# Spreading the blanking of a slot table and the splitting of weights over more steps

**Profiler page.** One profiled execution on the slowest core, in us unless ns is written; L12 is line 12 of the kernel. 1 busy time (PEld: TensorE's weight loads), 2 busy tenths in 40 slices (PEclk: granted clock), 3 DMA queues, 4 the chain that ended last, 5 costly groups with the idle time before them and its releaser, 6 DMA issues. The chain is left out here.

```text
span 662.9 us, 22717 instructions
## 1 busy us (share of the span) xinstructions
PE 532.4 (80%) x8307; PEld 441.1 (67%) x8307; DVE 528.4 (80%) x1599; ACT 450.1 (68%) x1397; POOL 431.8 (65%) x852
## 2 busy tenths in 40 slices
PE   3789778999999999999999999863078887888881
PEld 1566666776776777777777777742078887887781
DVE  4789969898898998988988988956256777677771
ACT  3678776877878778788778778752056665666560
POOL 3611948888778787687687687576426566566663
PEclk9989889999999999999999999985579999999996
DMA  8978801111121121111111111110234445554320
GB/s 223 273 257 290 256 11 34 47 56 26 51 60 26 45 59 34 45 49 37 52 34 49 54 27 36 51 17 35 92 82 109 109 114 112 105 115 101 80 61 1
DMA packets 94286, 54.95 MB, mean 83 GB/s; under 512 B 48074, under 2 KB 90477, under 8 KB 94178
## 3 DMA queue, kind: packets, MB, share of 16 engines
q1 hardware_dynamic: 75882, 27.50, 18.3%
q0 software_dynamic: 5984, 13.13, 6.1%
q10 hardware_dynamic: 12312, 12.87, 5.9%
HBM read 17.78 MB, written 27.55 MB: 68 GB/s over the span
## 5 line engine op out<-in xcount | busy, mean ns | idle before, releaser
L767 ACT ACTIVATE pr<-bS,nmax 128x128 f32<-128x128 f32 x512 | 139.0, 381 | 54.5 <-DVE nmax L928 54.5
L687 POOL DMA_INDIRECT out<-ysum,rows x91 | 100.0, 1099 | 79.0 <-DVE ysum L1120 56.9
L928 DVE TENSOR_REDUCE nmax<-bS 128x4 f32<-128x512 f32 x128 | 81.7, 679 | 2.3 <-PE bS L1196 2.2
L1107 DVE CAST staged<-staged 128x512 f16<-128x512 f32 x91 | 42.7, 469 | 44.5 <-ACT staged L845 40.4
L674 POOL DMA_INDIRECT slots<-pay,slot x64 | 64.4, 1006 | 19.0 <-issue 16.9
L1225 PE MATMUL bT<-ident,pr 128*128 128x128 f32 x512 | 69.9, 279 | 7.2 <-ACT pr L767 7.2
L1109 DVE TENSOR_TENSOR staged<-staged 128x512 f16<-128x512 f32 x91 | 63.0, 692 | 3.1
L845 ACT ACTIVATE staged<-bQ,bcols 128x128 f32<-128x128 f32 x124 | 35.5, 368 | 43.8 <-PE bQ L352 43.8
L1225 PEld LDWEIGHTS bT<-ident,pr 128*128 128x128 f32 x512 | 57.6, 143 | 9.4 <-ACT pr L767 9.4
L352 PE MATMUL bQ<-staged,experts 128*128 128x128 f16 x372 | 26.6, 222 | 28.0 <-issue 20.2
L629 POOL TENSOR_SCALAR ve<-mv 128x4 f32<-128x4 f32 x15 | 3.5, 235 | 69.3 <-DVE mv L969 69.3
(11 more groups left out here) (272 smaller groups left out, 2041.9 us busy)
## 6 DMA issues: line engine op xcount, KB each, us to landing
slots<-blank ACTq DMA_DIRECT2D x5, 1496.0 KB, 6.2
rows<-slots SPq DMA_DIRECT2D x22, 264.0 KB
slots<-blank ACTq DMA_DIRECT2D x3, 1632.0 KB, 11.0
adj<-in_adj SPq DMA_DIRECT2D x32, 128.0 KB, 2.4
xs<-in_x SPq DMA_DIRECT2D x7, 512.0 KB, 6.6
staged<-slots SPq DMA_TRANSPOSE x91
out<-ysum,rows POOLq DMA_INDIRECT x91, 2.4
staged<-in_L_ffn_W SPq DMA_DIRECT2D x1, 1024.0 KB
```

The lines of the kernel that those rows point to most:

```text
L687: nc.gpsimd.indirect_dma_start(flat, bass.IndirectOffsetOnAxis(rows[i // SET % SETS][:, i % SET, D:D + 1].bitcast(U32), 0), ysum[k][:, :], ...
L767: last = nc.scalar.activation(pr[l][r][:, j, a, :], bS[j][:, a * T:(a + 1) * T], ACT.Exp, bias=nmax[l][r][:, j, a:a + 1])
L928: nc.vector.tensor_reduce(nmax[l][r][:, j, :], bS[j][:, :].rearrange("p (a k) -> p a k", k=T), axis=AX.X, op=ALU.max, negate=True).then_in ...
L1107: nc.vector.tensor_copy(hg_hi[i % HIDDEN][:, :, :], hg[i % 2][:, :, :]).then_inc(H_hi, 1)
```

**Old kernel.**

- time, median of 3 runs: 668.0 us (666.57 to 668.06)
- the profiled execution: its own time: 664.64 us
- its span: 662.9 us
- busy share of the span: TensorE, VectorE, ScalarE, GpSimd: 80%, 80%, 68%, 65%
- mean granted clock of TensorE: 0.95
- DMA moved: 54.95 MB, mean 83 GB/s

**Reference program.**

```python
x = x + gnn(layernorm(x), adj, ...)      # two masked attention layers, 4 heads, then relu(x2 @ Wout + bout)
xn = layernorm(x)
_, idx = jax.lax.top_k(xn @ Wg + bg, 2)  # two of 8 experts for each token
h = gelu(einsum('td,edh->teh', xf, W1) + b1)
y = einsum('teh,ehd->ted', h, W2) + b2   # summed over the token's two experts
x = x + y
```

**Change tried.** A blanking transfer fills an eighth of the table. Before, two of them were issued in each of steps 2 to 5, all on one semaphore, and the first scatter waited for all eight. After, one is issued in each of steps 3, 5, 7, ..., 17, each with its own semaphore, and a scatter waits for those parts that hold tiles its group can open. The high parts of the expert weights (ScalarE) move from steps 2 to 5 to steps 4, 8, 12 and 16, and their rests (GpSimd) from steps 6 to 9 to steps 16, 18, 20 and 22. The splitting of the biases `b2` (GpSimd), all in step 5 before, is divided between steps 4, 5 and 6.

```diff
-        blank_set, blank_in, consts_set = sem("blank_set"), sem("blank_in"), sem("consts_set")
+        blank_set, consts_set = sem("blank_set"), sem("consts_set")
+        blank_in = [sem(f"blank_in{k}") for k in range(BLANKS)]
...
                 def low_ffn(part):
-                    pool.wait_ge(ffn_hi_set, 9)
+                    pool.wait_ge(ffn_hi_set, 3 + 2 * part)
...
-                def split_b2():
-                    pool.wait_ge(ffn_hi_set, 1)
-                    nc.gpsimd.memset(b2_rows[:, :, :], 0.0)
-                    nc.gpsimd.tensor_copy(b2_part[0][:, :, :], b2_f[:, :, :]).then_inc(b2_split, 1)
+                def split_b2(part):
+                    if part == 0:
+                        pool.wait_ge(ffn_in, 64)
+                        nc.gpsimd.memset(b2_rows[:, :, :], 0.0)
+                        nc.gpsimd.tensor_copy(b2_part[0][:, :, :], b2_f[:, :, :]).then_inc(b2_split, 1)
...
                 def scatter(u, r):
                     j = u // 2
                     pool.wait_ge(slot_set, j + 1)
-                    if j == 0:
-                        pool.wait_ge(blank_in, 16 * 8)
+                    open_tiles = min(((j + 1) * G * T + CLASSES * (SLOTS - 1)) // SLOTS, TILES)
+                    for part in range(BLANKS):
+                        if part * TILES // BLANKS < open_tiles:
+                            pool.wait_ge(blank_in[part], 16)
...
-                      {1: layer_1_weights, 2: lambda: (constants(), split_bout()), 4: low_gate, 5: split_b2,
-                       **{6 + part: lambda part=part: low_ffn(part) for part in range(4)}})
+                      {1: layer_1_weights, 2: lambda: (constants(), split_bout()), 5: lambda: (low_gate(), split_b2(1)),
+                       4: lambda: split_b2(0), 6: lambda: (split_b2(2), split_b2(3)),
+                       **{16 + 2 * part: lambda part=part: low_ffn(part) for part in range(4)}})
...
-                                  ).then_inc(blank_in, 16)
+                                  ).then_inc(blank_in[part], 16)
...
-                    **{2 + part: lambda part=part: (ffn_weights(part), blank_slots(2 * part), blank_slots(2 * part + 1))
-                       for part in range(4)},
+                    **{4 * (part + 1): lambda part=part: ffn_weights(part) for part in range(4)},
+                    **{3 + 2 * part: lambda part=part: blank_slots(part) for part in range(BLANKS)},
```

More of the change, by code:

```diff
@@ L98, in gnn_moe_kernel @@
     B2_ROWS = 65
+    BLANKS = 8
     LAST_UNIT, LAST_GROUP = UNITS - 1, GROUPS - 1
@@ new lines, in split_b2 @@
+                def split_b2(part):
[3 more added lines that the diff above has]
+                        nc.gpsimd.tensor_copy(b2_part[0][:, :, :], b2_f[:, :, :]).then_inc(b2_split, 1)
+                    if part == 1:
+                        pool.wait_ge(b2_split, 1)
+                        nc.gpsimd.tensor_tensor(b2_rest[:, :, :], b2_f[:, :, :], b2_part[0][:, :, :],
+                                                ALU.subtract).then_inc(b2_split, 1)
+                    if part == 2:
+                        pool.wait_ge(b2_split, 2)
+                        nc.gpsimd.tensor_copy(b2_part[1][:, :, :], b2_rest[:, :, :]).then_inc(b2_split, 1)
+                        pool.wait_ge(b2_split, 3)
+                        nc.gpsimd.tensor_copy(b2_rows[0:1, :, :], b2_part[0][0:1, :, :]).then_inc(b2_split, 1)
+                    if part == 3:
+                        pool.wait_ge(b2_split, 4)
+                        nc.gpsimd.tensor_copy(b2_rows[32:33, :, :], b2_part[1][32:33, :, :]).then_inc(b2_split, 1)
+                        pool.wait_ge(b2_split, 5)
+                        nc.gpsimd.tensor_tensor(b2_rows[64:65, :, :], b2_rest[64:65, :, :], b2_part[1][64:65, :, :],
+                                                ALU.subtract).then_inc(b2_split, 1)
+                        pool.wait_ge(b2_split, 6)
@@ L769, in exps @@
                         last.then_inc(S_empty[j], 1)
-                BLANKS = 8
                 def blank_slots(part):
```

**After the run.** Change in run time: +0.61%.

The changed kernel took 672.92 us (median of 9 runs, 669.25 to 673.66) against 667.68 us of the kernel before, run beside it (9 runs, 665.69 to 669.01): a ratio of 1.0061, with a 95% interval of 1.0043 to 1.0080. It is slower by some 5 us.

A forecast was written before the change was run, and what follows sets the result against it. The prediction took TensorE together with VectorE to set the pace in the first third; 4 to 5 us back in step 5 and about 1.5 us in step 2, together 6 us, gave 662 us, range 655 to 669.

The forecast's parts named there:

- The sum: Whole run: 4 to 5 us back in step 5 and about 1.5 us in step 2, together 6 us off.
- the 10.1 us of slack: Step 5: TensorE would come to the transposes 10.1 us after their first issue; issuing them should take about 8 us.
- The way to the other side: Steps 5 to 17: seven meetings, each 1.5 us of gate wait, lowered clock after; near 672 us; slower had chance 0.13.
- the seven meetings: Steps 5 to 17: each blanking meets its own step's transposes, seven times where there was one; 1.5 us each if waiting.
- The gain in step 5: Step 5, gate's transposes: one blanking instead of two ends the 3.65 us wait; 4 to 5 us back.
- the moved splitting lies off TensorE's path: GpSimd's splitting was held to lie off the path that makes TensorE wait, as GpSimd has idle time there.
- the last blanking that the first scatter into the table needs: Steps 3 to 7: the first scatter needs only parts issued there, the last some 10 us ahead of it.
- The gain in step 2: Step 2: ScalarE's 1.76 us wait for expert weights, idling TensorE 2.02 us, moves to step 4; about 1.5 us back.

**Why the prediction was wrong.**

The prediction was 662 us, faster, and the time came out at 672.92 us, slower. The main cause is that the blankings, spread out, met the DMA transposes of the gate in seven steps instead of one, and in six of these TensorE waited for the transposes. With each blanking but the first issued one step earlier, so that it met none of them, and nothing else altered, the kernel took 0.9927 of the time before instead of 1.0061: 1.3%, or about 9 us, hang on this meeting alone. With the blankings spread and the splitting left as it was, it took 1.0082; with the splitting moved and the blankings left, 0.9951.

**The sum put the meetings of the later steps at nothing.** This is the step that failed. The prediction worked out step 5 alone: beside one blanking the four transposes would take about 8 us to issue and be done before TensorE came to them, 10.1 us after their first issue. It then took 6 us off in all, and the same meeting in steps 7 to 17 entered the sum at 0 us. In the eleven steps from 9 to 20 (counted by ScalarE's reads of `xT`, one to a step) the changed kernel lost 9.7 us.

For step 5 the reading was right: 7.5 us of issuing, and the gate did not wait. But the 10.1 us of slack were those of step 5, which was itself drawn out: TensorE's clock was down from 74 to 78 us in it. In an undisturbed later step of the kernel before, here step 11, the transposes and the gate stand like this:

```profile
156.15 5.79 SPq L470 DMA_TRANSPOSE x2T<-pay  x4
...
164.59 0.18 PE L352 MATMUL bX<-wg_hi,x2T 128*128 128x8 f16 x1
```

That is 8.4 us from first issue to gate, and it is so in every such step of that kernel from 9 on, up to the last but one group. What has to fit into it is the issue of all four transposes and the landing of the last. In the kernel before the last is issued at 159.9 us and lands 3.1 us later, 6.9 us after the first issue. In the changed kernel the same step has a blanking: the last is issued at 160.0 us, 6.3 us after the first, and lands 4.0 us later, at 164.0 us. That is 10.3 us, and TensorE waits 1.73 us. First the kernel before, then the changed one:

```profile
L470 SPq DMA_TRANSPOSE x2T<-pay x4: 1168/1246/2002, 156.1 to 159.9; - x4
DMA to landing us min/median/max: 2.3/2.8/3.4
```

```profile
L472 SPq DMA_TRANSPOSE x2T<-pay x4: 1168/2078/2729, 153.8 to 160.0; - x4
DMA to landing us min/median/max: 4.0/5.7/7.8
```

After the change the distance from first issue to gate is 9.1 to 10.8 us in steps 9 to 17, and TensorE waits 0.57 to 2.22 us for the transposes in each of the six steps from 7 to 17. The row with the 8.4 us was in the trace of before. Slower issuing is not all of it: in step 7 the slack was 10.4 us before, and the last transpose was issued 3.8 us after the first in both kernels, but in the changed one, beside the blanking, it landed 7.9 us after its issue instead of 3.7 us at the most, and TensorE waited 1.03 us for it.

**The way to the other side was named, but held unlikely.** The prediction put the seven meetings at 1.5 us each with a lowered clock after them and came to 672 us, but gave every slower end together a chance of 0.13. Its mechanism was the right one. That the figure fits so well is in part luck: seven times 1.5 us on top of 662 us is 672.5 us already, with nothing for the clock, while six meetings made TensorE wait, and the gains elsewhere were smaller than thought. In the eleven steps from 9 to 20 the loss in the profiled execution was 3.4 us of more idle time and 6.3 us of more busy time at a lower clock: TensorE was at 1.2 GHz six times, for some 3 us each, five times at a wait of the gate. The step with the shortest wait, 0.57 us, was 1.7 us longer (14.38 us instead of 12.71). With the blankings alone spread, a wait of 0.53 us in the same step was followed by no fall of the clock and the step took 12.75 us. What decides whether the clock falls stays open.

**The gain in step 5 was right for the blanking, and half of it was lost with the splitting.** Expected were 4 to 5 us from having one blanking there instead of two, out of some 6 us that step 5 was thought to lose. (By the reads of `xT` it took 17.9 us and its neighbours 14.0 and 14.1 us, so it lost some 4 us.) With the blankings alone spread, the steps from 4 to 9 were 3.8 us shorter; in the changed kernel, which also moves the splitting, 1.8 us. The trace points to the subtraction of the biases, moved to the front of GpSimd's step 5: there a small operation of VectorE took 2.02 us instead of 0.21, and TensorE's wait behind VectorE grew from 1.24 to 3.56 us. So the claim that the moved splitting lies off TensorE's path was wrong in this place, through VectorE. How much time it is worth stays open: in a kernel with the blankings shifted, moving the subtraction to step 4 brought VectorE's operation to 0.51 us and TensorE's wait from 3.56 to 1.75 us, but the whole time did not move (658.67 against 658.92 us). The Trainium skill, in "SBUF — State Buffer", section "Who interferes with whom", says that a VectorE instruction with two inputs in SBUF contends with a GpSimd instruction that reads SBUF, and that the second to start is blocked until the first ends. The trace agrees: VectorE's operation reads SBUF twice, started 0.16 us after GpSimd's and ended 0.06 us after it, at 71.35 us.

**The blankings did hold the first scatter.** The prediction had the last blanking that the first scatter into the table needs some 10 us ahead of it. It was issued 9.6 us ahead, but landed 8.6 us after its issue, and GpSimd stood 2.23 us for it. No run shows whether that cost time.

**The gain in step 2 was right.** ScalarE's wait for the expert weights went, and `xT` came 1.6 us earlier in that step; 1.5 us were expected.

**What to carry to other kernels.**

Spreading a bulk transfer does not make it harmless; what counts is which other transfer it shares its moment with, and who waits for that one. Before spreading, take the slack of that transfer from the undisturbed steps it will be spread over, not from the one step that was in trouble, and put the bulk where nothing waits for a transfer: one step's shift, with the same bytes and the same number of transfers, was worth 1.3% here, while the changed kernel with this shift is 0.7% faster than the kernel before. The price of a short wait on TensorE has to be looked up in the trace together with the clock behind it: here a wait of about half a microsecond cost 1.7 us in one kernel and nothing in another.

**What the runs showed of the hardware that was not expected.**

A single transfer of 1.5 MB on ScalarE's queue, issued together with four transposes on SyncE's queue, stretches their issuing from 5.0 to 6.1 us to 7.5 to 8.6 us, and their slowest landing from 3.7 us at the most to 7.3 to 8.3 us (steps 7 to 17 of the kernel before and of the changed one). It is itself slower for it: 7.9 us to land instead of 6.3 us with the blankings shifted. The Trainium skill, in "DMA: Bandwidth & Descriptors", section "Issuing engines are not separate DMA queues", says that transfers started by different engines run on the same DMA engines and interleave; the trace agrees, with these numbers.

In the changed kernel TensorE's clock fell to 0.50 for about 3 us at waits as short as 0.57 us, though TensorE was 90% busy over those eleven steps. It did not fall at the wait of 1.03 us in step 7, nor, with the blankings alone spread, at four waits of 0.53 to 1.78 us. It also fell once in the changed kernel (from 273.4 us, in step 19) where no blanking was in the way and the gate did not wait; that step took 14.16 us instead of 12.71. What sets it off stays open.

The loss left a small trace behind it: from step 9 on VectorE's conversion of slot numbers takes 0.48 us instead of 0.17 us in most groups of the changed kernel, and most odd steps from 21 to 29 are 0.39 us longer (13.10 instead of 12.71). In the kernel with the blankings shifted and in that with the splitting alone it takes 0.17 us in those steps again. That the engines had slipped against each other and met where they had passed before is only an argument.
